# A new order for the attention pipeline, a hinted loop jump, and six softmax adds on GpSimd

**Profiler page.** How to read it: one execution, slowest core, us unless ns; L and a number is a source line. 1 busy time by engine, 2 the same in 40 slices (tenths; PEclk the granted TensorE clock), 3 DMA queues, 4 the chain that set the end, 5 groups by cost and what they waited for, 6 DMA issues and landing times.

```text
span 2009.7 us, 33304 instructions
## 1 busy us (share of the span) xinstructions
PE 1901.3 (95%) x9090; PEld 1532.9 (76%) x9090; DVE 1575.7 (78%) x2831; ACT 1232.8 (61%) x2381; POOL 988.1 (49%) x907
## 2 busy tenths in 40 slices
PE   7999999999999999999999999999996699999998
PEld 5777777777777777777777777777774488888886
DVE  4888888788878878888888888888888566655553
ACT  4777777677767767777777777777776321122221
POOL 1556565656656655665665656565655332211110
PEclk9999999999999999999999999999997799999999
DMA  4011111112111101111111101111114455501100
GB/s 126 22 38 48 27 43 27 45 27 53 27 44 27 48 29 49 25 46 34 38 46 24 50 22 48 27 43 32 33 27 126 126 183 194 188 27 43 42 21 22
DMA packets 103035, 107.91 MB, mean 54 GB/s; under 512 B 16560, under 2 KB 73904, under 8 KB 100784
## 3 DMA queue, kind: packets, MB, share of 16 engines
q1 hardware_dynamic: 99824, 100.59, 17.5%
q0 software_dynamic: 1280, 4.20, 0.5%
q10 hardware_dynamic: 1728, 0.79, 0.2%
HBM read 80.25 MB, written 25.30 MB: 53 GB/s over the span
## 4 chain that ended last, share of the span: by engine, by line
PE 78%; DVE 8%; issue 6%; ACT 4%; DMA 2%; DVEq 0%; ACTq 0%; POOL 0%; SPq 0%; POOLq 0%
PE bank L777 8%; PE bank L779 7%; PE bank L778 7%; PE bank L843 6%; PE bank L808 6%; PE bank L809 5%; PE bank L810 5%; PE bank L845 5%; PE bank L844 5%; PE bank L1408 3%; PE bank L1409 3%; PE bank L1148 3%; PE bank L1149 3%; PE bank L1150 3%; PE bank L1392 2%
## 5 line engine op out<-in xcount | busy, mean ns | idle before, releaser
L521 POOL TENSOR_TENSOR lo_odd<-p_odd,p_hi 128x512 fp32r<-128x512 f32 (+1 forms) x352 | 394.4, 1132 | 338.4 <-ACT p_hi L537 147.1
L521 POOL TENSOR_TENSOR lo_even<-p_even,p_hi 128x512 fp32r<-128x512 f32 (+3 forms) x288 | 325.7, 1142 | 268.9 <-ACT p_hi L537 113.1
L688 DVE TENSOR_TENSOR top<-bank,top 128x512 f32<-128x512 f32 (+2 forms) x528 | 311.5, 590 | 126.1 <-ACT p_odd L537 71.2
L777 PE MATMUL bank<-x_hi,w_hi 128*128 128x512 f32 x768 | 321.8, 419 | 40.3 <-issue 14.6
L537 ACT ACTIVATE p_hi<-p_odd 128x512 fp32r<-128x512 f32 (+1 forms) x352 | 199.6, 567 | 187.0 <-PE bank L845 181.3
L779 PE MATMUL bank<-x_hi,w_lo 128*128 128x512 f32 x768 | 303.4, 395 | 0.0
L778 PE MATMUL bank<-x_lo,w_hi 128*128 128x512 f32 x768 | 302.7, 394 | 0.0
L843 PE MATMUL bank<-p_hi,v_hi 128*128 128x512 f32 (+3 forms) x640 | 253.8, 397 | 9.7 <-ACT z_raw L537 6.9
L537 ACT ACTIVATE p_hi<-p_even 128x512 fp32r<-128x512 f32 (+3 forms) x288 | 164.3, 571 | 142.8 <-PE bank L845 139.8
L808 PE MATMUL bank<-q_hi,k_hi 128*128 128x512 f32 (+3 forms) x640 | 236.5, 370 | 0.0
L845 PE MATMUL bank<-p_hi,v_lo 128*128 128x512 f32 (+3 forms) x640 | 235.7, 368 | 0.0
(11 more groups left out here) (122 smaller groups left out, 3991.0 us busy)
## 6 DMA issues: line engine op xcount, KB each, us to landing
rinv_all<-rinv_scratch SPq DMA_DIRECT2D x64, 256.0 KB, 3.7
z_scratch<-z_raw SPq DMA_DIRECT2D x64, 256.0 KB, 2.4
zt_raw<-z_scratch SPq DMA_DIRECT2D x16, 1024.0 KB, 4.8
x_raw<-in_xT SPq DMA_DIRECT2D x4, 1024.0 KB, 6.7
f_raw<-in_w SPq DMA_DIRECT2D x16, 256.0 KB, 3.8
f_raw<-in_w2T SPq DMA_DIRECT2D x16, 256.0 KB, 2.6
wo_raw<-in_wo SPq DMA_DIRECT2D x8, 512.0 KB, 3.4
x_t<-in_x SPq DMA_DIRECT2D x16, 256.0 KB, 4.9
```

The costliest lines, as they stand in the source:

```text
L521: pool.tensor_tensor(slot(s, n, True)[:, 0:w], slot(s, n)[:, 0:w], p_hi[:, n % PRING, 0:w].bitcast(F32), ALU.subtract).then_inc(lo_done, 1)
L777: nc.tensor.matmul(out[:], w_hi[:, col, c, :], x_hi[:, c, blk], start=(c == 0), stop=False)
```

**Timings so far.**

| What | Number |
| --- | --- |
| profiled execution / its span | 2011.39 us / 2009.7 us |
| busy in the span: TensorE, VectorE, ScalarE, GpSimd | 1901.3, 1575.7, 1232.8, 988.1 us |
| mean granted clock of TensorE in the span | 0.982 |
| 1500 to 1600 us (end of attention): TensorE busy, granted clock | 61.59 us, 0.80 |
| 1600 to 2010 us (projection, feed-forward): TensorE busy, granted clock | 398.17 us, 0.99 |
| TensorE, 100 to 1530 us, waiting for z_raw (L537), once | 4.3 us |
| the same, for top (L688), and for lo_even (L521) | 2.3 us, 0.9 us |
| one add of a 128x512 tile on VectorE (L724, mean) | 587 ns |
| one subtraction of a 128x512 tile on GpSimd (L521, mean, 100 to 1530 us) | 1296 ns |

**Reference program.**

```python
def _L0_attn_ref(x, W_Q, W_K, W_V, W_O, b_Q, b_K, b_V, b_O):
    q = jnp.einsum('bpd,hde->bphe', x, W_Q) + b_Q
    k = jnp.einsum('bpd,hde->bphe', x, W_K) + b_K
    v = jnp.einsum('bpd,hde->bphe', x, W_V) + b_V
    scores = jnp.einsum('bqhe,bkhe->bhqk', q, k) / ATTN_SCALE
    causal = jnp.tril(jnp.ones((S, S), bool))
    scores = jnp.where(causal, scores, IGNORE)
    attn = jax.nn.softmax(scores, axis=-1)
    z = jnp.einsum('bkhe,bhqk->bqhe', v, attn)
    return jnp.einsum('bqhe,hed->bqd', z, W_O) + b_O
...
x = _layernorm(x + _L0_attn_ref(...))
x = _layernorm(x + _L0_ffn_ref(...))   # w1, w2 reduced to -1, 0, 1; gelu
```

**Modification.** The positions are moved: the units are put in another order (v0 ahead of k2), the score tiles start at 9.75 instead of 9.0, the product with V follows 24.25 instead of 25 later, and the chain from subtraction to that product is 4.5 instead of 5 long; the offsets within it are a table with new values. The loop is opened with a hint for its closing jump. In groups 1, 2 and 3, GpSimd adds tiles 2 and 3, and then tile 6 and tile 10 where the group has them, in `total`; VectorE adds the others in `acc` and at the end adds `acc` and `total` where it copied `acc`. A group's first tiles are summed in pairs, so the six adds take in nine tiles of a head.

```diff
--- before.py
+++ after.py
@@ -38,9 +38,14 @@
 SBANKS = 3
 SLOTS = 27
 PRING = 4
-UNITS = ("q0", "k0", "q1", "k1", "q2", "k2", "q3", "v0", "v1", "k3", "v2", "v3")
+UNITS = ("q0", "k0", "q1", "k1", "q2", "v0", "k2", "q3", "v1", "k3", "v2", "v3")
 STEP = NT / len(UNITS)
-S_AT, LAG, LEAD = 9.0, 25.0, 5.0
+S_AT, LAG, LEAD = 9.75, 24.25, 4.5
+
+
+AFTER = dict(
+    copy=0.7, exp=1.2, hi=2.3, sum=1.2, lo=2.55, total=0.45, tsum=1.1, rinv=0.9, z=0.5, norm=2.2,
+    early=0, diag=1.45, tmax=0.9, top=0.3, after=0, vx=1.65, v=0.15, w0=1.05, w1=1.75, sep=1.65)
 
 
 def width(i):
@@ -58,7 +63,11 @@
 
     if g == 0:
         return [("dve", (j,)) for j in range(4)]
-    return [("dve", (0, 1))] + [("dve", (j,)) for j in range(2, 4 * (g + 1))]
+    on_pool = [(2, 3)] + [(j,) for j in (6, 10)[:g - 1]]
+    taken = {j for op in on_pool for j in op}
+    on_dve = [(0, 1)] + [(j,) for j in range(4 * (g + 1)) if j > 1 and j not in taken]
+    plan = [("pool", op) for op in on_pool] + [("dve", op) for op in on_dve]
+    return sorted(plan, key=lambda op: op[1][-1])
 
 
 def sum_table():
@@ -81,16 +90,16 @@
     at, taken = {}, []
     for n, u in enumerate(UNITS):
         at[("unit", n)] = (n * STEP, n % 2)
-    small = {("vx", int(u[1])): (n + 1) * STEP + 1.2 for n, u in enumerate(UNITS) if u[0] == "v"}
-    small.update({("tmax", g): S_AT + ENDS[g] - 1 + 1.2 for g in range(GROUPS)})
+    small = {("vx", int(u[1])): (n + 1) * STEP + AFTER["vx"] for n, u in enumerate(UNITS) if u[0] == "v"}
+    small.update({("tmax", g): S_AT + ENDS[g] - 1 + AFTER["tmax"] for g in range(GROUPS)})
     for key, pos in sorted(small.items(), key=lambda x: x[1]):
         while True:
             n, rest = int(pos // STEP), pos - int(pos // STEP) * STEP
-            if rest < 1.2:
-                pos = n * STEP + 1.2
-            elif rest > 2.9:
-                pos = (n + 1) * STEP + 1.2
-            if all(abs((pos - t + NT / 2) % NT - NT / 2) >= 0.5 for t in taken):
+            if rest < AFTER["w0"]:
+                pos = n * STEP + AFTER["w0"]
+            elif rest > AFTER["w1"]:
+                pos = (n + 1) * STEP + AFTER["w0"]
+            if all(abs((pos - t + NT / 2) % NT - NT / 2) >= AFTER["sep"] for t in taken):
                 break
             pos += 0.2
         taken.append(pos)
@@ -118,33 +127,34 @@
         put((n + 1) * STEP, "unit", n)
         if u[0] == "v":
             put(at[("vx", int(u[1]))][0], "vx", int(u[1]))
-            put(at[("vx", int(u[1]))][0] + 0.3, "v", int(u[1]))
+            put(at[("vx", int(u[1]))][0] + AFTER["v"], "v", int(u[1]))
     for i, (g, kt) in enumerate(TILES_IN):
         pos = S_AT + i
         put(pos, "s", i)
-        put(pos + 0.4, "copy", i)
-        put(pos + LAG - LEAD, "sub", i)
-        put(pos + LAG - LEAD + 0.9, "exp", i)
-        put(pos + LAG - LEAD + 1.3, "hi", i)
-        put(pos + LAG - LEAD + 2.25, "lo", i)
+        put(pos + AFTER["copy"], "copy", i)
+        post = pos + LAG - LEAD
+        put(post, "sub", i)
+        put(post + AFTER["exp"], "exp", i)
+        put(post + AFTER["hi"], "hi", i)
+        put(post + AFTER["lo"], "lo", i)
         put(pos + LAG, "pv", i)
     for g in range(GROUPS):
         for eng, js in sum_plan(g):
-            put(S_AT + first_tile(g) + js[-1] + LAG - LEAD + 1.2, "sum", g, eng, js)
+            put(S_AT + first_tile(g) + js[-1] + LAG - LEAD + AFTER["sum"], "sum", g, eng, js)
         last = S_AT + ENDS[g] - 1
         top = at[("tmax", g)][0]
         put(top, "tmax", g)
-        put(top + 0.1, "top", g)
-        use = max(top + 1.0, S_AT + first_tile(g) + LAG - LEAD - 0.5)
-        put(use - 0.7, "diag", g)
+        put(top + AFTER["top"], "top", g)
+        use = max(top + AFTER["after"], S_AT + first_tile(g) + LAG - LEAD - AFTER["early"])
+        put(use - AFTER["diag"], "diag", g)
         put(use, "shift", g)
-        end = last + LAG - LEAD + 1.2
-        put(end + 0.1, "total", g)
-        put(end + 0.5, "tsum", g)
-        put(end + 0.9, "rinv", g)
-        put(end + (0.9 if g else 2.5), "spread", g)
-        put(last + LAG + 0.2, "z", g)
-        put(max(last + LAG, end + 0.9) + 2.5, "norm", g)
+        end = last + LAG - LEAD + AFTER["sum"]
+        put(end + AFTER["total"], "total", g)
+        put(end + AFTER["tsum"], "tsum", g)
+        put(end + AFTER["rinv"], "rinv", g)
+        put(end + (0 if g else 1.6) + AFTER["rinv"], "spread", g)
+        put(last + LAG + AFTER["z"], "z", g)
+        put(max(last + LAG, end + 0.9) + AFTER["norm"], "norm", g)
     for n, pos in enumerate((26.0, 36.0, 43.0)):
         put(pos, "split", n)
     for n, pos in enumerate((5.0, 8.0, 10.0)):
@@ -328,6 +338,7 @@
     hi_done = sem("hi_done")
     lo_done = sem("lo_done")
     sum_dve = sem("sum_dve")
+    sum_pool = sem("sum_pool")
     total_ready = sem("total_ready_s")
     tsum_full = sem("tsum_full")
     total4_ready = sem("total4_ready")
@@ -387,7 +398,7 @@
 
         run(Head(None, 0), first_frame())
         run(Head(None, 1), frame(False, False))
-        with eng.Fori(Head.LEAST, H - 2, 2) as h:
+        with nc.Fori(Head.LEAST, H - 2, 2, engines=(eng.engine,), hint_back_edge=True) as h:
             run(Head(h, 0), frame(False, False))
             run(Head(h, 1), frame(False, False))
         run(Head(None, H - 2), frame(False, False))
@@ -511,13 +522,28 @@
                     pool.tensor_tensor(b_cur[:, n:n + 1], b_raw[:, n:n + 1], zeros[:, n:n + 1], ALU.add
                                        ).then_inc(b_set, 1)
                     split(after, n)
+                elif kind == "sum" and it[2] == "pool":
+                    i0 = first_tile(n)
+                    tiles = [i0 + j for j in it[3]]
+                    rank = sum_of[tiles[0]][1]
+
+                    head.wait(pool, exp_done, NT, tiles[-1] + 1)
+                    if len(tiles) == 2:
+
+                        head.wait(pool, tsum_full, GROUPS, n)
+                        a = slot(head.parity, tiles[0])
+                    else:
+
+                        head.wait(pool, sum_pool, SUMS["pool"], rank - 1)
+                        a = total[:]
+                    pool.tensor_tensor(total[:], a, slot(head.parity, tiles[-1]), ALU.add).then_inc(sum_pool, 1)
                 elif kind == "lo":
                     w, s = width(n), head.parity
                     eng, rank = sum_of[n]
 
                     head.wait(pool, hi_done, NT, n + 1)
 
-                    head.wait(pool, sum_dve, SUMS[eng], rank)
+                    head.wait(pool, sum_dve if eng == "dve" else sum_pool, SUMS[eng], rank)
                     pool.tensor_tensor(slot(s, n, True)[:, 0:w], slot(s, n)[:, 0:w],
                                        p_hi[:, n % PRING, 0:w].bitcast(F32), ALU.subtract).then_inc(lo_done, 1)
                 elif kind == "norm":
@@ -726,9 +752,14 @@
                 elif kind == "total":
 
                     head.wait(dve, sum_dve, SUMS["dve"], sum_ends[n]["dve"])
-
-                    head.wait(dve, tsum_full, GROUPS, n)
-                    op = dve.tensor_copy(total[:], acc[:])
+                    if n == 0:
+
+                        head.wait(dve, tsum_full, GROUPS, 0)
+                        op = dve.tensor_copy(total[:], acc[:])
+                    else:
+
+                        head.wait(dve, sum_pool, SUMS["pool"], sum_ends[n]["pool"])
+                        op = dve.tensor_tensor(total[:], acc[:], total[:], ALU.add)
                     op.then_inc(total_ready, 1)
                 elif kind == "rinv":
 
```

**Forecast.** TensorE was taken to bound the heads of attention. From 2011.5 us, 20 us for the announced jump and 15 us of other TensorE waits were subtracted, giving 1976 us, range 1956 to 2003.

**After the run.** Run time went down by 2.8%.

The changed kernel takes 1953.43 us, the median of runs between 1952.24 and 1954.19 us, against 2011.32 us for the kernel before in the runs beside it: 0.9716 of the time, 95% interval 0.9699 to 0.9733, or 57.9 us less. That is 2.6 us faster than the range forecast reached.

The account below looks back on a forecast made before the run.

Parts of the forecast that it names:

- the range forecast: Whole kernel: predicted time between 1956 and 2003 us, around 1976 us.
- That TensorE sets the time in the heads: Heads of attention: TensorE bounds them, busy 193.4 of 200 us, against 171 for VectorE and 120 for GpSimd.
- The jump, 20 us: Loop's closing jump in attention: five jumps of 4.6 us cost 23 us; announcing them was counted as 20 us gained.
- The other waits, "somewhat under half of the 34.5 us": TensorE's listed waits apart from the jump, 100 to 1530 us: of 34.5 us, about 15 would come back.
- The end of attention, left out: Outside the heads: the other stages were said not to change; no gain was counted.
- The adds are off the path: Softmax sums in the heads: six adds moved to GpSimd don't themselves set the time; they only bring VectorE's links earlier.
- that they bring VectorE's links forward: Heads: with the adds moved to GpSimd, VectorE's links come earlier; no separate size was given.
- Their price: Nine softmax-sum tiles taken from VectorE at about 0.59 us each: 5.3 us of a head's 95.
- The way to the other side, 48 us of waits for low parts: Product with V waits 0.75 us at each of 64 query groups: about 2039 us in all; chance of slower 0.12.

**Why the prediction was too cautious.**

**The main cause of the outcome is the spacing of a few links from VectorE to TensorE, worth 39 us; the hint for the loop's jump is worth 17 us on the kernel before, and everything else together about 1 us.** With the hint alone the kernel before took 1993.65 us. With the hint and the new spacing of the diagonal, the total, the reduced maxima and the transposes of v it took 1954.75 us, the whole change 1953.43 us. With the old spacing put back into the changed kernel, heads went from 91.4 to 94.0 us and the time to 1995.17 us. The links were moved together, never one by one.

**That TensorE sets the time in the heads: right.** It was busy 193.4 of 200 us before and 196.9 after, and but for 7 us at the end of attention the gain showed in the length of the heads as TensorE's matmuls mark it.

**The jump, 20 us: right in kind and nearly in size.** Per head with a jump, 4.6 us were counted and 3.7 to 5.0 us disappeared; the hint alone made the kernel 17 us faster. That it came so near is in part luck: the changed kernel without the hint took 1958.46 us, so beside the new order the hint is worth only 5 us, and with 128 instructions put ahead of TensorE's code that kernel took 1984.25 us.

**The other waits, "somewhat under half of the 34.5 us": the step that failed.** The prediction added up TensorE's listed waits apart from the jump, 34.5 us, and counted 15 us of them as gain. The new spacing gave 39 us, over two and a half times the 15 us, and more than all 34.5 us. Two things were wrong. For taking less than half no reason was given; the matmul rows' waits for VectorE's links, 27.1 us between 100 and 1450 us with the hint alone, fell to 6.2 us with the new spacing beside it. And the sum took these rows for what the links cost; for short waits they show too little. After the change the matmul rows without the jump still list 30.4 us of waits in as many heads, hardly less than 34.5, since waits for GpSimd had come, yet a head had become 2.0 us shorter. In the kernel before with the hint alone, the transposes of the total (L850) show how a wait hides; first the matmuls, then the weight loads of the same two places:

```profile
710.03 0.39 PE L779 MATMUL bank<-x_hi,w_lo 128*128 128x512 f32 x1
710.71 0.66 PE L850 MATMUL bank<-ident,total 128*128 128x128 f32 x4 [0.29 <-DVE total L731]
...
719.97 0.40 PE L779 MATMUL bank<-x_hi,w_lo 128*128 128x512 f32 x1
720.35 0.66 PE L850 MATMUL bank<-ident,total 128*128 128x128 f32 x4
```

```profile
710.70 0.42 PEld L850 LDWEIGHTS bank<-ident,total 128*128 128x128 f32 x4 [0.71 <-DVE total L731]
...
720.35 0.42 PEld L850 LDWEIGHTS bank<-ident,total 128*128 128x128 f32 x4 [0.42 <-DVE total L731]
```

With the new spacing beside the hint the same step takes 0.23 us, which is the spacing of unhindered matmuls of 512 columns:

```profile
703.58 0.39 PE L779 MATMUL bank<-x_hi,w_lo 128*128 128x512 f32 x1
703.81 0.60 PE L850 MATMUL bank<-ident,total 128*128 128x128 f32 x4
```

At 710.71 the next matmul began 0.68 us after the one before instead of 0.23, so 0.45 us were lost; the matmul row says 0.29. At 720.35 it began after 0.38 us, 0.15 lost, and the matmul row says nothing. A matmul is shown 0.39 us long while the next can start after 0.23, so 0.16 us of every wait lie under the end shown for the matmul ahead. The weight-load rows say 0.71 and 0.42, too much in their turn, as a load that isn't held up begins some 0.2 us ahead of its matmul (at 703.63 for the matmul at 703.81). With the hint alone the matmul rows between 100 and 1450 us listed 27.1 us for VectorE's links, and the weight-load rows 55.5 us for the diagonal, the total and the reduced maximum. What the heads gained by the new spacing, from 93.5 to about 91.2 us in 15 heads, is 34 us and lies between the two; the other 5 us came at the end of attention. Added up over 13 heads of these two traces (with the hint alone, and with the new spacing beside it), the distances of matmul starts, set against the shortest usual ones, show where it came from: 14.9 us at the projection unit that follows the reduced maximum, 10.0 at the transposes of the total, 9.6 at the shift and none at the transposes of v, less 10.2 us of new waits at the product with V. For the first three the matmul rows had listed 24.4 us.

**The end of attention, left out: 7 us.** The prediction took the waits of the heads alone; of the rest it said that nothing changes. The last head's shift waited once for 7.9 us for a subtraction of VectorE, when no unit was left to fill in. With the changed order that wait was 0.7 us.

**The adds are off the path: right with the new spacing, wrong without it.** With all adds back on VectorE the changed kernel took 1958.27 us, and heads without a jump were as short, 91.4 us. Alone, in the old positions, the adds made the kernel slower, 2026.53 us: one diagonal of a head took VectorE 1.56 us instead of 0.68 beside the busier GpSimd, and the shift waited for it. What was said of them, that they bring VectorE's links forward, didn't show: the new spacing works with VectorE at 178.5 busy us in 200 as well as at 170.4. Their price was misread, which no term of the sum used: 587 ns was the mean over tiles of 128 to 512 columns, and an add of a 128x512 tile took VectorE 694 ns in the kernel before, so nine are 6.2 us. VectorE was busy only 3.9 us less a head in the changed kernel (1513.6 us in all instead of 1575.7), in part because its diagonals had become longer (917 ns on average before, 1303 ns after).

**The way to the other side, 48 us of waits for low parts: it came, at half the size, and not from the adds.** That way was that the adds and the shorter lead would let the product with V wait for the low parts. Between 100 and 1450 us it waits 18.4 us for GpSimd in the changed kernel (25.3 us up to 1480 us), and 23.5 us with the adds back on VectorE; with the hint and the new spacing in the old order it is 7.8 us. So the wait goes with the other positions, the lead among them, which were not taken apart. The heads pay for it inside their 91.4 us; it didn't outweigh what the links gave.

**What to carry to other kernels.**

In an engine's list, put a consumer far enough behind its producer that the producer's whole chain fits, at its slow durations too, and other work between. Here 0.25 to 0.75 of a tile's step more between producer and consumer for the total and the diagonal (an estimate of 0.6 to 1.8 us, from 93.4 us for the 40 steps of a head), together with small operations moved away from the units that use their banks next, was worth 39 us of 2011, while taking nine tiles of adds off VectorE was worth 5 us at most. Size the waits of TensorE by the distance between matmul starts against the undisturbed distance; its matmul rows understate a short wait and the weight-load rows overstate it (0.29 and 0.71 us for 0.45 lost at 710.71 us with the hint alone). An announced jump is cheap insurance: its worth was 17 us on the kernel before and 5 us on the changed one, and would be 31 us on the changed one with its code moved, if the hint takes the whole stop there too, which was not run.

**What the runs showed of the hardware that was not expected.**

The stop of TensorE at a loop's jump depends on the place of the code. Without the hint it was 2.1 to 3.5 us in the kernel before, 5.0 to 6.5 us with 128 instructions put ahead and the same order, at most 0.3 us in the changed kernel, and 2.9 to 5.0 us in the changed kernel with its code moved likewise. With the hint no wait of TensorE for "issue" is left, in the kernel before or in the changed one. Why the length of the stops varies with the place was not settled. Each engine has its own stop: in the kernel before VectorE's was 1.3 to 1.4 us and ScalarE's 1.9 to 2.3, in the changed kernel without the hint 2.0 to 2.2 and 1.5 to 2.0, though TensorE's had nearly gone.

After the stop of 2.71 us in the kernel before, matmuls started every 0.43 us instead of 0.23, about half the rate, from 746.63 us until about 750 us (0.53 was granted in that stretch, and 0.50 from 748 to 750 us); the granted clock of 743 to 753 us was 0.83 on average, and 1.00 in the 5 us after. After the shortest of these stops, 2.09 us up to 937.13 us, the spacing of 0.43 us came only from the fifth matmul on. After the stop of 0.29 us in the changed kernel without the hint the starts stayed at 0.23 us, and the granted clock of 536 to 541 us was 1.00.

How long VectorE takes for the diagonal, a product of two tiles in SBUF, depends on GpSimd. In the kernel before and in the changed one it took 0.68 us with GpSimd idle when it started, and where GpSimd had an operation running with 0.47, 0.64 or 1.14 us left it took 1.02, 1.19 and 1.69 us, so it ended 0.55 us after that operation. Three of the four diagonals of a head in the changed kernel take 1.4 to 1.7 us, and the new spacing covers them.
